# Third edge stage: window sums added straight from PSUM, between the steps of the scores

## What was changed

In the third stage (`dots`) the additions read the two p_z banks directly, and TensorE waits for the addition that frees a bank before it fills it again. The five additions stand behind the first multiply, the second multiply, the first score reduction, the second score reduction, and the forward scan. ScalarE copies only partitions 96 to 125 of a bank, for the table. The exponential is taken twice, first into PSUM (p_ex), from where VectorE reads the weights, then into the row buffer. The forward scan is written over its input in PSUM, and the tile fw goes.

```diff
--- before.py
+++ after.py
@@ -586,7 +586,7 @@
             NZ = 2 if dots else 5
 
 
-            DONE = (0, 2, 3, 4, 5) if dots else (0, 1, 2, 3, 4)
+            DONE = (3, 4, 5, 5, 5) if dots else (0, 1, 2, 3, 4)
             BOTH = ((0, 2), (2, GG))
             TURNS = (None, None) if dots else (2, 4)
             name = f"e{l}_"
@@ -600,14 +600,13 @@
                 prod = sb(f"{name}prod", [W, GG, 2 * D], F32, ph) if dots else sb(f"{name}prod", [W, G * H], F32, ph)
                 sc = sb(f"{name}sc", [W, S, GH], F32, ph)
                 df = sb(f"{name}df", [W, S, GH], F32, ph)
-                fw = sb(f"{name}fw", [GH, TE], F32, ph)
                 mx = sb(f"{name}mx", [GH, TE], F32, ph)
                 p_all = ph.enter_context(nc.psum_tensor(name + "p_q", [W, NG * 512], F32))
                 p_q = [p_all[:, k * 512:(k + 1) * 512] for k in range(NG)]
                 p_z = [ph.enter_context(nc.psum_tensor(f"{name}p_z{k}", [W + 1, 512], F32)) for k in range(NZ)]
                 p_turn = ph.enter_context(nc.psum_tensor(f"{name}p_turn", [128, 512], F32))
                 p_sc, p_m = p_turn[0:GH, 0:TE], p_turn[0:W, TE:TE + S * GH]
-                p_ex = None if dots else p_turn[0:W, TE + S * GH:TE + 2 * S * GH].rearrange("p (q h) -> p q h", h=H)
+                p_ex = p_turn[0:W, TE + S * GH:TE + 2 * S * GH].rearrange("p (q h) -> p q h", h=H)
                 p_iota = None if dots else ph.enter_context(nc.psum_tensor(name + "p_iota", [128, 512], F32))
                 s_iota = sem(name + "iota")
                 s_ld = [sem(f"{name}ld{k}") for k in range(K)]
@@ -710,7 +709,10 @@
                         act.wait_ge(s_df, n + 1)
                         power = df[:].rearrange("p s (g h) -> p g s h", h=H)
                         into = [rowbuf[k][0:W, :, V0 + D:V0 + D + H]]
-                        if not dots:
+                        if dots:
+                            act.wait_ge(s_wv, n * 2 + 2)
+                            into.insert(0, p_ex)
+                        else:
                             act.wait_ge(s_wv, n * 2)
                             into.append(p_ex)
                         for ex in into:
@@ -744,8 +746,8 @@
                                 weigh(n + 1, (k + 1) % K)
                             act.wait_ge(s_z, n * G + (S * g + S + K * G))
                             if dots:
-                                act.wait_ge(s_acc, n * GG + (g + 1))
-                                a.activation(zb[k % KZ][:, g, :], p_z[g % NZ][:, 0:RW], ACT.Copy).then_inc(s_zb, 1)
+                                a.activation(zb[k % KZ][96:W + 1, g, :], p_z[g % NZ][96:W + 1, 0:RW], ACT.Copy
+                                             ).then_inc(s_zb, 1)
                             else:
                                 a.activation(zb[k][96:W + 1, g, :], p_z[g % NZ][96:W + 1, 0:RW], ACT.Copy
                                              ).then_inc(s_zb, 1)
@@ -843,11 +845,12 @@
                             if ahead and g == TURNS[1]:
                                 turn_maxima(n + 1)
                             if g in (0, GG // 2):
-                                pe.wait_ge(s_wv, n * 2 + (1 + (g > 0)))
+                                pe.wait_ge(s_wv, n * 2 + (1 + (g > 0) + (2 if dots else 0)))
+                            if dots and g == 0:
+                                pe.wait_ge(s_w, n * 2 + 2)
                             if g < GG:
                                 pe.wait_ge(s_zb, n * GG + (g + 1))
-                                if not dots:
-                                    pe.wait_ge(s_acc, n * GG + (g + 1 + KZ * GG - NZ))
+                                pe.wait_ge(s_acc, n * GG + (g + 1 + KZ * GG - NZ))
                                 for q in range(S * g, S * g + S):
                                     mm(p_z[g % NZ][:, 0:RW], hot[k][:, q, :], rowbuf[k][0:W, q, V0:V0 + RW],
                                        start=q == S * g, stop=q == S * g + S - 1).then_inc(s_z, 1)
@@ -865,6 +868,8 @@
                     dve.sem_inc(s_sc, 1)
                     dve.sem_inc(s_red, 1)
                     dve.sem_inc(s_mx, K)
+                    if dots:
+                        dve.sem_inc(s_wv, 2)
                     v.memset(acc[:], 0.0).then_inc(s_acc, KZ * GG)
 
                     def one_hot(n, k, q):
@@ -876,7 +881,7 @@
                         into = acc[:, bass.ds(wins[g], 1), :].rearrange("p a b -> p (a b)")
                         dve.wait_ge(s_zb, n * GG + (g + 1 + NZ))
                         dve.wait_ge(s_acc, n * GG + (g + KZ * GG))
-                        v.tensor_tensor(into, into, zb[k % KZ][:, g, :] if dots else p_z[g % NZ][:, 0:RW], ALU.add
+                        v.tensor_tensor(into, into, p_z[g % NZ][:, 0:RW], ALU.add
                                         ).then_inc(s_acc, 1)
                         if ahead and not dots:
                             for q in range(S * g, S * g + S):
@@ -910,8 +915,11 @@
                         dve.wait_ge(s_rows[k], r * (16 * G) + 16 * count)
                         if dots:
                             multiply(n, k, 0)
+                            add_before(0, 1)
                             multiply(n, k, 1)
+                            add_before(1, 2)
                             score(n, 0, s_red)
+                            add_before(2, 3)
                             score(n, 1, s_sc)
                         else:
                             dve.wait_ge(s_q, n + (1 + K))
@@ -923,16 +931,16 @@
                             v.scalar_tensor_tensor(out=sc[:].rearrange("p s c -> p (s c)"),
                                                    in0=prod[:], scalar=0.2, in1=prod[:],
                                                    op0=ALU.mult, op1=ALU.max).then_inc(s_sc, 1)
-                        add_before(DONE[0], DONE[1])
+                        add_before(3 if dots else DONE[0], DONE[1])
                         dve.wait_ge(s_tsc, n + 1)
                         dve.wait_ge(s_ld[k], r * 32 + 32)
 
-                        v.tensor_tensor_scan(out=fw[:], data0=gates[k][:, 0:TE], data1=p_sc, initial=FAR,
+                        v.tensor_tensor_scan(out=p_sc, data0=gates[k][:, 0:TE], data1=p_sc, initial=FAR,
                                              op0=ALU.add, op1=ALU.max).then_inc(s_fw, 1)
                         add_before(DONE[1], DONE[2])
                         dve.wait_ge(s_fw, n + 1)
                         v.tensor_tensor_scan(out=mx[:, ::-1], data0=gates[k][:, 1:TE + 1][:, ::-1],
-                                             data1=fw[:, ::-1], initial=FAR,
+                                             data1=p_sc[:, ::-1], initial=FAR,
                                              op0=ALU.add, op1=ALU.max).then_inc(s_mx, 1)
                         add_before(DONE[2], DONE[3])
                         dve.wait_ge(s_tm, n + 1)
@@ -943,10 +951,10 @@
                         v.tensor_tensor(df[:].rearrange("p s c -> p (s c)"), sc[:].rearrange("p s c -> p (s c)"), p_m,
                                         ALU.subtract).then_inc(s_df, 1)
                         add_before(DONE[3], DONE[4])
-                        dve.wait_ge(s_w, n + 1 if dots else n * 2 + 2)
+                        dve.wait_ge(s_w, n * 2 + (1 if dots else 2))
                         for part in (slice(0, S * (GG // 2)), slice(S * (GG // 2), G)):
                             rows = rowbuf[k][0:W, part, V0:V0 + D].rearrange("p q (h d) -> p q h d", h=H)
-                            weight = rowbuf[k][0:W, part, V0 + D:V0 + D + H] if dots else p_ex[:, part, :]
+                            weight = p_ex[:, part, :]
                             v.tensor_tensor(rows, rows, weight.unsqueeze(3).to_broadcast(
                                 [W, part.stop - part.start, H, D // H]), ALU.mult).then_inc(s_wv, 1)
                         add_before(DONE[4], GG)
```

## What the kernel has to compute

```python
# second network block, attention over the edges (N=3125 nodes, D=256, H=8 heads, 53125 edges sorted by dst)
qkv = (h @ W_qkv + b_qkv).reshape(n, 3, H, DH)
q, k, v = (qkv[:, 0], qkv[:, 1], qkv[:, 2])
score = jnp.einsum('ehd,ehd->eh', q[dst], k[src]) * SCALE
mx = jax.ops.segment_max(score, dst, num_segments=n)
ex = jnp.exp(score - mx[dst])
denom = jax.ops.segment_sum(ex, dst, num_segments=n)
attn = ex / denom[dst]
msg = attn[:, :, None] * v[src]
h_new = jax.ops.segment_sum(msg, dst, num_segments=n)
h_out = jnp.transpose(h_new, (0, 2, 1)).reshape(n, DIM)
return (h_out + h) @ W_out + b_out
...
x = x + gat_two_layers(layernorm(x))      # edge stages 1 and 2 (H=4, H=1)
x = x + moe_ffn_16_experts(layernorm(x))
x = x + attention(layernorm(x))           # edge stage 3 (H=8), above
x = x + moe_ffn_8_experts(layernorm(x))
```

## Where the time went without the edit

| what | value |
|---|---|
| median of 3 runs | 3251.41 us (3245.01 to 3269.31) |
| profiled execution | 3246.53 us, span 3244.8 us |
| TensorE matmul busy | 2587.5 us, 80% of the span |
| VectorE busy | 2002.9 us, 62% |
| ScalarE busy | 1288.1 us, 40% |
| GpSimd busy | 1755.0 us, 54% |
| granted TensorE clock, mean | 0.808 |
| 2000 to 2560 us (third edge stage): VectorE, GpSimd, TensorE busy | 83 to 86, 78 to 79, 81 to 84 us in each full 100 us |
| the same stretch: DMA share, rate | 0.79 to 0.81, 232 to 235 GB/s |
| the same stretch: granted clock | 0.85 to 0.89 |

### Its profile

How to read it: one execution, slowest core, us unless ns; L and a number is a source line. 1 busy time by engine, 2 the same in 40 slices (tenths; PEclk the granted TensorE clock), 3 DMA queues, 4 the chain that set the end, 5 groups by cost and what they waited for, 6 DMA issues and landing times. The chain is left out here.

```text
span 3244.8 us, 53877 instructions
## 1 busy us (share of the span) xinstructions
PE 2587.5 (80%) x12400; PEld 2104.3 (65%) x12401; DVE 2002.9 (62%) x4425; ACT 1288.1 (40%) x2956; POOL 1755.0 (54%) x1712
## 2 busy tenths in 40 slices
PE   4688888886887888866999367888888877699996
PEld 3466666665665666655999145666666656699996
DVE  4677777665776676775333748888888885422221
ACT  3333333323343333332223126656666644133332
POOL 0677777732777777700454017777777723133332
PEclk9667767777777777775999688888888886699998
DMA  5566666633666666505666447888888701756554
GB/s 99 161 155 161 153 160 156 156 77 108 157 154 158 149 156 154 146 10 180 204 212 196 116 126 234 234 233 232 230 236 233 233 16 44 247 180 185 185 182 126
DMA packets 216031, 529.98 MB, mean 163 GB/s; under 512 B 67602, under 2 KB 109075, under 8 KB 207693
## 3 DMA queue, kind: packets, MB, share of 16 engines
q0 software_dynamic: 100512, 281.90, 34.8%
q1 hardware_dynamic: 112765, 245.49, 23.8%
q10 hardware_dynamic: 2688, 1.82, 0.2%
HBM read 489.21 MB, written 43.06 MB: 164 GB/s over the span
## 5 line engine op out<-in xcount | busy, mean ns | idle before, releaser
L677 POOL DMA_INDIRECT e_rowbuf<-row_tab,e_idx x1422 | 1433.3, 1008 | 715.9 <-issue 329.8
L135 PE MATMUL e_p_z<-e_rowbuf,e_hot 125*126 125x264 f32 (+2 forms) x2880 | 922.3, 476 | 26.5 <-DVE e_rowbuf L950 20.1
L135 PEld LDWEIGHTS e_p_z<-e_rowbuf,e_hot 125*126 125x126 f32 x2880 | 643.4, 234 | 180.2 <-issue 44.5
L750 ACT ACTIVATE e_zb<-e_p_z 30x264 f32<-30x264 f32 (+1 forms) x480 | 174.7, 379 | 513.5 <-PE e_p_z L135 510.5
L1873 ACT ACTIVATE x_ht<-x_p_h,x_pack 128x128 f32<-128x128 f32 x704 | 201.2, 368 | 437.0 <-PE x_p_h L135 437.0
L135 PEld LDWEIGHTS x_p_h<-x_xt,x_pack 128*128 128x128 f32 x2816 | 338.1, 194 | 6.0
L135 PE MATMUL x_p_h<-x_xt,x_pack 128*128 128x128 f32 x2816 | 338.5, 277 | 0.0
L135 PE MATMUL x_p_y<-x_w,x_ht 128*128 x1408 | 323.4, 379 | 0.0
L135 PE MATMUL e_p_q<-z,e_codet 125*125 x960 | 304.7, 478 | 20.7 <-ACT e_codet L695 20.7
L135 PEld LDWEIGHTS e_p_q<-dwin,e_codet 125*125 125x125 f32 x1920 | 265.2, 222 | 77.7 <-issue 74.5
L135 PE MATMUL e_p_q<-dwin,e_codet 125*125 x1920 | 266.5, 271 | 49.4 <-issue 26.6
(11 more groups left out here) (350 smaller groups left out, 3094.2 us busy)
## 6 DMA issues: line engine op xcount, KB each, us to landing
e_codet<-code_tab SPq DMA_DIRECT2D x144, 610.4 KB
x_pack<-in_pack SPq DMA_DIRECT2D x56, 1030.0 KB, 5.1
x_pack<-in_pack SPq DMA_DIRECT2D x64, 516.0 KB, 3.5
e_rowbuf<-row_tab,e_idx POOLq DMA_INDIRECT x1422, 5.6
x_w<-in_w SPq DMA_DIRECT2D x16, 512.0 KB, 7.8
x_w<-in_w SPq DMA_DIRECT2D x8, 1024.0 KB, 11.9
x_got<-y_tab SPq DMA_DIRECT2D x10, 560.0 KB
row_tab<-kv SPq DMA_DIRECT2D x5, 1120.0 KB
```

Source lines behind the costliest of these rows:

```text
L135: return nc.tensor.matmul(*args, **kw)
L677: g.indirect_dma_start(out=rowbuf[k][:, q, 0:ATT[l]["ROW"]], out_offset=None, in_=row_tab[l], in_offset=bass.IndirectOffsetOnAxis(ap=idx[k ...
L750: a.activation(zb[k][96:W + 1, g, :], p_z[g % NZ][96:W + 1, 0:RW], ACT.Copy).then_inc(s_zb, 1)
```

## Timing with the edit

About level: a run takes 0.23% more time than it did.

The kernel after takes 3256.52 us in the median of 20 runs (3250.19 to 3262.43), the kernel before 3249.32 us (20 runs): a ratio of 1.0023, 95% interval 1.0014 to 1.0032. It is slower by about 7 us, 0.2%. The profiled execution of after has a span of 3253.7 us, against 3244.8 us.

The account below looks back on a forecast made before the run. A new loop through VectorE, TensorE and ScalarE was to replace GpSimd's pace: 5.8 or 7.1 us plus 7.9 gave 13.7 or 15.0, mixed 14.1 to 14.2 against 14.1. Over 48 batches that made 3252 us, range 3206 to 3290.

Parts of the forecast that it names:

- GpSimd set the pace: Third stage before the change: ten gathers of 1110 ns with 0.3 us between set 14.1 us a batch.
- the PSUM operands would free it: Third stage: operands in PSUM could remove the gathers' stretching, lowering GpSimd's floor from 14.1 to 12.65 us a batch.
- at most 70 us: Upper bound over the third stage's 48 batches if GpSimd's floor falls to 12.65 us a batch.
- VectorE would meet TensorE and ScalarE early: Third stage: bank 0's addition precedes the second multiply and banks 2 to 4 wait for additions; no separate size.
- this loop would take the gain: Third stage: a new loop through VectorE, TensorE and ScalarE takes 14.1 to 14.2 us a batch, against 14.1.
- from the end of the backward scan to the end of ScalarE's copy of bank 0: First part of a third-stage batch: 5.6 us at a fast clock plus about 0.2, or about 7.1 us.
- The 0.2 us put down for the second exponential: Third stage, backward scan's end to bank 0's copied end: a second exponential adds about 0.2 us.
- the rest of the batch behind ScalarE's copy: To the next backward scan's end: 8.28 us less 1.22, plus about 1.05, less 0.2, giving 7.9 us.
- The mix of quick and slow: Third-stage batches: 13.7 us for a quick one, 15.0 for a slow one, 14.1 to 14.2 mixed.
- a slow clock of TensorE makes a slow batch: Third stage: bank 0's copy ends 5.6 us after the scan at a fast clock; a slow batch takes 15.0 us.
- The strongest way to the other side: Third stage: TensorE's clock stays high, every batch quick, waits overlap better: 13.2 us, 3208 us; faster by over 1%, chance 0.2.
- VectorE meets the first addition too early: Third stage: bank 0's addition, now before the second multiply, makes VectorE meet TensorE and ScalarE early; no separate size.

Follow-up runs that it names:

- the run of the places alone: Against the changed kernel, ScalarE copies whole banks to SBUF again, additions read that copy, and TensorE no longer waits for additions; 3349.6 us against 3248.74, ratio 1.0308.

## Review

### Why the prediction was right

**The cause of the outcome.** The change joins a part that gains with a part that takes the gain. With the weights and the forward scan in PSUM alone the kernel took 3222.4 us against 3248.7, 0.9% faster. With the additions at their new places on top of that, read from PSUM and with TensorE's wait for them, it took 3256.5 us: they cost 34 us, and the sum is +7 us. With the additions alone it took 3251.5 us against 3248.7: there they cost only 3 us. The two costs do not add up, as is to be expected where a batch is held by the longer of two loops: the additions make a loop of about 14 us a batch, as long as the one that the gathers set before. The change shortened one and lengthened the other.

**That GpSimd set the pace, and that the PSUM operands would free it: right, shown.** Gathers took 1110 ns before, 985 with the operands alone, 952 after, 1058 with the additions alone. So both the operands read from SBUF and the additions read from SBUF stretched them; weights and forward scan were moved together, so their shares are not told apart. The Trainium skill, "GPSIMD Engine Reference", section "Specifications", says that GpSimd's SBUF interfaces are shared with VectorE and contend with VectorE instructions that have two SBUF inputs; the four numbers agree.

**That this was worth at most 70 us: right as a bound, far from reached.** The operands alone gave 26 us. Their batches swing between 12.3 us, below the 12.65 reckoned for ten gathers, and 16.7, with VectorE still waiting for rows in 14 of 40 batches, standing without a shown reason for 10.6 us in 7, and TensorE at a granted clock of 0.83 to 0.90. GpSimd was then idle for about 45 us of 560 beyond its 0.3 us per gather, so it no longer set the pace alone. What held that kernel was not tested; the DMA engines, busy for a share of 0.77 to 0.82, are one candidate.

**That VectorE would meet TensorE and ScalarE early, and that this loop would take the gain: right.** That the new order takes the gain is shown by the run with the operands alone against the changed kernel, 3222.4 and 3256.5 us. The length of the loop was nearly right. Forecast from the end of the backward scan to the end of ScalarE's copy of bank 0: 5.8 us in a quick batch, 7.1 in a slow one. Measured in after: 5.85 and 7.2 (a batch whose scan ends at 2340.79 and whose copy ends at 2347.99). The slow batch of before that the 7.1 was read from has 7.3 (2309.72 to 2317.01). The 0.2 us put down for the second exponential came true as well: with the additions alone, where there is one exponential, the stretch takes 5.6 us. ScalarE's own work ahead of the copy holds it in the quick batch, so the second exponential pushes it back.

**The term that was too small: the rest of the batch behind ScalarE's copy.** It was forecast at 7.9 us and took 7.95 to 8.4 in all but a few batches without the stop of 1.5 us (2276.96 to 2284.92, 2290.77 to 2299.13). VectorE now waits 0.2 to 0.7 us for the turned scores, a wait that an addition filled before. Where VectorE stands for 1.5 us ahead of the first product and the clock is high, the rest is 8.9 to 9.35 us.

**The mix of quick and slow came near its number partly by luck.** The forecast had 13.7 us for a quick batch, 15.0 for a slow one, and a mix of 14.1 to 14.2, so about a third slow. Measured without the stage's first step: 31 of 46 batches at 13.93 us, seven slow ones by TensorE's clock at 15.26, and eight at 14.96 that are slow by VectorE's stop, which the forecast did not have; 14.31 in all. Fewer batches were slow by the clock than assumed, each kind was about 0.25 us longer, and the stops added the rest.

**That a slow clock of TensorE makes a slow batch: right for seven of the 15 long ones.** In after the 16 matmuls that spread most of the queries take 3.72 us at a granted clock of 1.00 and 5.40 us where it falls to 0.62 (2341.0 to 2343.6 us). How much the clock can cost shows with the additions at the new places reading copies and TensorE unchecked: behind an idle stretch of 2.83 us and eight short matmuls the spreading began at 0.50, and the kernel took 3349.6 us. A wait that spread TensorE's sums between VectorE's steps brought 3249.1 us. The Trainium skill, "TensorE: Matmul & The Clock Gate", section "What's actually happening", says that the throttled state is the default and activity releases it; these runs agree.

**The strongest way to the other side, faster at 3208 us with the clock high in every batch: half of it came.** The mean granted clock of the stage rose from 0.85-0.89 to 0.96-1.00. The time did not follow, because with the clock at 1.00 a batch still takes 13.8 us or more: there the copy of bank 0 waits for ScalarE's own work and not for TensorE. The 13.2 us a batch of that forecast assumed overlaps that are not there.

**That VectorE meets the first addition too early: the wait is there, but taking it away gains nothing.** With that addition behind the second multiply its wait for ScalarE's copy fell from 23.1 us to 6.4, and the kernel took 3259.2 us against 3246.1. TensorE's pause moved and grew, and the long batches lengthened by about what the short ones gained. So the cost sits in the ring of additions and banks as a whole. How it divides between the three additions no longer hidden, VectorE's stops and the bank waits was not measured one by one. VectorE's wait of 0.4 us for the exponential gives no sign of a cost of its own: in the quick batch it stands ahead of a wait of 0.62 us for the copy.

### What to carry to other kernels

When a freed engine stops being the pace, what counts is the next longest loop, so change operands and order in separate runs: here the operands alone gave 26 us, and the order that came with them took 34. Work placed in the gaps of a chain is free only where the chain would have waited anyway; an addition moved from behind a wait to the front of the chain pays its full length and uncovers the wait it used to fill. Where short bursts on TensorE alternate with pauses, look at the granted clock of the work that follows the pause before counting on the burst's early end.

### What the runs showed of the hardware that was not expected

- A wait added to TensorE made the kernel about 100 us faster (3349.6 to 3249.1 us). The work is the same; in the batches looked at, its idle time came in pauses of 0.3 to 0.9 us and not in one of 2.8 us, and the granted clock of the stage went from 0.81 to 0.95-1.00. TensorE finished its later sums no earlier than VectorE could take them, and was quicker in the spreading, which VectorE waits for.
- TensorE's own waiting for the scores before each turning, 68.2 us in 39 batches before and 24.0 us in 37 after, goes with its granted clock in the two kernels, 0.87 and 0.98 over the same stretch; in the run of the places alone it is 96.2 us in 34 batches, at 0.81.
- VectorE stands for 1.5 us at the first product of most turns of its loop over three batches, where the profile shows nothing that it waits for: 10.7 us in 7 stops in after, 13.7 in 9 with the additions alone. Before, it mostly waits for rows at that place, and only one such stop shows (1.6 us). The cause is open.
- The gathers are not all stretched by an overlapping VectorE instruction with two SBUF inputs: before, one at 2283.08 us under the weighting took 1.97 us, and one at 2299.14 us under the weighting took 0.95.
